# Gated delta-rule products: the widening of the gates moved from VectorE to POOL, their copy to ScalarE, and the block solver spread over the chunks

## The diff under test

POOL now widens the gates of every chunk, into four buffers instead of two; ScalarE copies the gates to `gall`; VectorE does neither. POOL's solver takes four heads in one operation instead of two, in 25 parts for each four heads (`shares(1150, 4)`), one part at every second chunk from chunk 40 on, so that it ends at chunk 140; the inverses are stored in the four chunks behind it. The load of the next `comp` waits for the matmul on the gates as before, by a count shifted by the two more buffers, and for ScalarE's copy (`kept`).

```diff
--- before.py
+++ after.py
@@ -1660,7 +1660,7 @@
         P = Pools(nc, ctx, "f")
         comp = [P.sb(f"comp{j}", [128, CKQ]) for j in range(JB)]
         bq = [P.sb(f"bq{u}", [128, 4, 2, 128]) for u in range(2)]
-        gu = [P.sb(f"gu{u}", [128, H, SUB]) for u in range(2)]
+        gu = [P.sb(f"gu{j}", [128, H, SUB]) for j in range(JB)]
         dec = [P.sb(f"dec{j}", [128, H, SUB]) for j in range(JB)]
         pk = [P.sb(f"pk{j}", [128, 2, H, 32]) for j in range(JB)]
         pq = [P.sb(f"pq{j}", [128, H, SUB]) for j in range(JB)]
@@ -1670,12 +1670,13 @@
         sums = [kq[u][hh][:].rearrange("p a b i -> p (a b i)") for u in range(2) for hh in range(2)] + [dsum[0][:]]
         total = g.total[:].rearrange("p (c s q) -> p c s q", s=2, q=4)
         c_in, p_out = P.sems("c_in", JB), P.sems("p_out", JB)
-        made, gu_ready = P.sem("made"), P.sem("gu_ready")
+        made, gu_ready, kept = P.sem("made"), P.sem("gu_ready"), P.sem("kept")
         b_in, r_out, solved, summed, gated = (P.sem(n) for n in ("b_in", "r_out", "solved", "summed", "gated"))
         tfull, tfree, dfull, dec_ready, dec_free = (P.sem(n) for n in ("tfull", "tfree", "dfull", "dec_ready", "dec_free"))
         kfull, kfree, p_ready, out_free = (P.sem(n) for n in ("kfull", "kfree", "p_ready", "out_free"))
         NB = NCH // JB
         FB = CG // JB
+        parts = shares(1150, 4)
         spans = [(0, 64), (64, 128), (128, NCH)]
 
         def steps(eng, step):
@@ -1708,7 +1709,8 @@
                     if more:
 
                         hold(sp, K, tfull, c * 2 + 2)
-                        hold(sp, K, dfull, c + 3)
+                        hold(sp, K, dfull, c + JB + 1)
+                        hold(sp, K, kept, c + 1)
                         load(c + JB, j)
                     if e:
                         leave(c - 1, (j - 1) % JB)
@@ -1751,16 +1753,35 @@
                 for j in range(0, 32, 8):
                     unit(pool, g, j)
 
-                pool.drain()
-                hold(pool, K, b_in, 128)
-                for h in range(0, H, 2):
-                    for m in range(31, 0, -1):
-                        take_off(pool, g.blocks, g.inverse, g.tmp, h, h + 2, m)
-                pool.drain().then_inc(solved, 1)
-                hold(pool, K, solved, 1)
-                for j in range(0, 32, 8):
-                    for q in range(2):
-                        pool.dma_start(inverses(inv, 0, q)[:, j:j + 8], g.inverse[halfs[q], j:j + 8].rearrange("p j h i -> p j (h i)")).then_inc(r_out, 16)
+
+                def widen(i, j):
+                    c = i * JB + j
+                    hold(pool, K, c_in[j], (i + 1) * 16)
+                    hold(pool, K, dfull, c + 1)
+                    pool.tensor_tensor(gu[j][:], g.steps[:].unsqueeze(1).to_broadcast([128, H, SUB]),
+                                       comp[j][:, DECAY:DECAY + H].unsqueeze(2).to_broadcast([128, H, SUB]), ALU.mult)
+                    pool.drain().then_inc(gu_ready, 1)
+
+                with pool.Fori(0, FB + 2) as i:
+                    for j in range(JB):
+                        widen(i, j)
+                for c in range(JB * (FB + 2), NCH):
+                    widen(c // JB, c % JB)
+                    n = c - JB * (FB + 2)
+                    e = n - 4 * len(parts)
+                    if e < 0 and n % 2 == 0:
+                        if n == 0:
+                            hold(pool, K, b_in, 128)
+                        k = n // 2
+                        h = 4 * (k // len(parts))
+                        for m in parts[k % len(parts)]:
+                            take_off(pool, g.blocks, g.inverse, g.tmp, h, h + 4, m)
+                    elif 0 <= e < 4:
+                        if e == 0:
+                            pool.drain().then_inc(solved, 1)
+                            hold(pool, K, solved, 1)
+                        for q in range(2):
+                            pool.dma_start(inverses(inv, 0, q)[:, 8 * e:8 * e + 8], g.inverse[halfs[q], 8 * e:8 * e + 8].rearrange("p j h i -> p j (h i)")).then_inc(r_out, 16)
                 hold(pool, K, r_out, 128)
                 for j in range(0, 32, 8):
                     unit(pool, g, j)
@@ -1801,7 +1822,7 @@
                     if a:
                         pe.wait_ge(gu_ready, c + 1)
                         pe.wait_ge(dec_ready, c + 1)
-                        pe.matmul(dsum[u][:], g.later[:], gu[u][:].rearrange("p h i -> p (h i)"), start=True, stop=True).then_inc(dfull, 1)
+                        pe.matmul(dsum[u][:], g.later[:], gu[j][:].rearrange("p h i -> p (h i)"), start=True, stop=True).then_inc(dfull, 1)
                 steps(pe, step)
                 pe.wait_ge(kfree, NCH + 2)
                 pe.wait_ge(dec_ready, NCH + 2)
@@ -1816,12 +1837,14 @@
             def _(act):
                 def step(i, j):
                     c, u = i * JB + j, j % 2
+                    act.wait_ge(c_in[j], (i + 1) * 16)
+                    act.activation(gall[:, bass.ds(c, 1), :].rearrange("p a h -> p (a h)"), comp[j][:, DECAY:DECAY + H], ACT.Copy).then_inc(kept, 1)
                     act.wait_ge(kfull, c + 1)
                     for n in range(2):
                         act.wait_ge(tfull, c * 2 + n + 1)
                         act.activation(bq[u][:, :, n, :], turned[n][:].rearrange("p (a b) -> p a b", a=4), ACT.Copy).then_inc(tfree, 1)
                     act.wait_ge(dec_free, c + 1)
-                    act.wait_ge(dfull, c + 3)
+                    act.wait_ge(dfull, c + JB + 1)
                     act.activation(dec[j][:], dsum[u][:].rearrange("p (h i) -> p h i", h=H), ACT.Exp).then_inc(dec_ready, 1)
                 with act.Fori(0, NB) as i:
                     for j in range(JB):
@@ -1839,7 +1862,7 @@
 
             @block.vector
             def _(dve):
-                for s, n in ((tfree, 2), (kfree, 2), (kfull, 2), (dfull, 2), (dec_ready, 2), (out_free, JB), (dec_free, JB)):
+                for s, n in ((tfree, 2), (kfree, 2), (kfull, 2), (dfull, JB), (dec_ready, 2), (out_free, JB), (dec_free, JB)):
                     dve.drain().then_inc(s, n)
                 dve.tensor_copy(g.later[:], K.later[:])
                 dve.tensor_copy(g.upto[:], K.upto[:])
@@ -1857,24 +1880,10 @@
                     dve.tensor_copy(g.uptoq[:, halfs[s]], g.upto[:, halfs[1 - s]])
                 dve.drain().then_inc(made, 1)
 
-                def prepare(i, j, c):
-
-                    u = j % 2
-                    dve.wait_ge(c_in[j], (i + 1) * 16)
-                    dve.wait_ge(dfull, c + 1)
-                    dve.tensor_copy(gall[:, bass.ds(c, 1), :].rearrange("p a h -> p (a h)"), comp[j][:, DECAY:DECAY + H])
-                    dve.tensor_tensor(gu[u][:], g.steps[:].unsqueeze(1).to_broadcast([128, H, SUB]),
-                                      comp[j][:, DECAY:DECAY + H].unsqueeze(2).to_broadcast([128, H, SUB]), ALU.mult).then_inc(gu_ready, 1)
-
                 blocks = lambda a: a.rearrange("p h (b i) -> p b h i", b=2)
 
-                def step(i, j, b, more):
+                def step(i, j, b):
                     c, u = i * JB + j, j % 2
-                    if more:
-                        if j + 1 < JB:
-                            prepare(i, j + 1, c + 1)
-                        else:
-                            prepare(i + 1, 0, c + 1)
                     if b:
                         d, w = (j - 1) % JB, 1 - u
                         dve.wait_ge(dec_ready, c + 2)
@@ -1890,15 +1899,12 @@
                         dve.nop().then_inc(kfree, 1)
                         dve.nop().then_inc(dec_free, 1)
 
-                prepare(0, 0, 0)
                 for j in range(JB):
-                    step(0, j, j >= 1, True)
-                with dve.Fori(0, NB - 2) as i:
+                    step(0, j, j >= 1)
+                with dve.Fori(0, NB - 1) as i:
                     for j in range(JB):
-                        step(i + 1, j, True, True)
-                for j in range(JB):
-                    step(NB - 1, j, True, j < JB - 1)
-                step(NB, 0, True, False)
+                        step(i + 1, j, True)
+                step(NB, 0, True)
                 dve.wait_ge(gated, len(spans))
                 go = keep[:, 1:NCH + 1]
                 dve.tensor_tensor(g.rest[halfs[1]], g.rest[halfs[1]], go[halfs[1]].unsqueeze(2).to_broadcast([SUB, NCH, H]), ALU.mult)
```

## What the kernel has to compute

```python
def _forward(h, Wq, Wgate, Wk, Wv, Wb, Wa, A_log, dt_bias, Wg, o_norm_weight, Wo):
    scores = jax.nn.softmax((h @ Wgate).astype(jnp.float32), axis=-1)
    rw, sel = jax.lax.top_k(scores, TOPK)                 # 2 of 4 memories for each token
    ...
    q = _l2norm(_silu(h @ Wq).reshape(Bs, Ls, H, DK))
    k = _l2norm(_silu(h @ Wk).reshape(Bs, Ls, H, DK))
    v = _silu(h @ Wv).reshape(Bs, Ls, H, DV)
    beta = jax.nn.sigmoid(h @ Wb)
    g = -jnp.exp(A_log) * jax.nn.softplus((h @ Wa).astype(jnp.float32) + dt_bias)
    ...
    def step(S, x):
        qt, kt, vt, bt, gt = x
        S = S * jnp.exp(gt)[..., None, None]
        kv = jnp.einsum('bhk,ebhkv->ebhv', kt, S)
        delta = (vt[None] - kv) * bt[..., None]
        S = S + kt[None, :, :, :, None] * delta[..., None, :]
        ot = jnp.einsum('bhk,ebhkv->ebhv', qt * scale, S)
        return (S, ot)
    ...
x = x + _L0_gnn_ref(_layernorm(x, axis=-1), src, dst, deg, ...)
x = x + _L0_ffn_ref(_layernorm(x, axis=-1)[None], ...)[0]
x = x + _L1_gnn_ref(_layernorm(x, axis=-1), edge_index, ...)
x = x + _L1_ffn_ref(_layernorm(x, axis=-1)[None], ...)[0]
```

## Where the time went without the edit

| what | value |
| --- | --- |
| time, median of 3 | 7212.51 us (7204.47 to 7217.73) |
| profiled execution: time, span | 7212.37 us, 7210.8 us |
| products stage: first and last start of the widening (L1866) | 3990.9 and 4653.0 us |
| solver on POOL in that stage: first operation starts, last ends | 4156.9 and 4447.2 us |
| L1881 (mask of the decays, VectorE) at 4500 to 4640 us, POOL idle | 684 ns |
| L1865 (copy of the gates, VectorE) in the same stretch | 172 ns |
| L2100, a 128x512 f32 multiplication by a broadcast operand on POOL | 1112 ns |
| matmuls of one chunk, and VectorE's busy time of 4500 to 4600 us | 42, 76.97 us |
| stretches with 126 and 92 matmuls in 20 us | 4130 to 4150 and 4460 to 4480 us |

### One profiled run, no edit

One profiled execution on the slowest core, in us unless ns is written; L12 is line 12 of the kernel. 1 busy time (PEld: TensorE's weight loads), 2 busy tenths in 40 slices (PEclk: granted clock), 3 DMA queues, 4 the chain that ended last, 5 costly groups with the idle time before them and its releaser, 6 DMA issues. The chain is left out here.

```text
span 7210.8 us, 149593 instructions
## 1 busy us (share of the span) xinstructions
PE 6378.0 (88%) x48274; PEld 3814.7 (53%) x48274; DVE 4018.8 (56%) x10301; ACT 2121.4 (29%) x4078; POOL 2271.9 (32%) x1461
## 2 busy tenths in 40 slices
PE   3998999999966799979999776788888889897999
PEld 1444444444422455534444444577878788785444
DVE  3775444444343445467666677654555555454655
ACT  1332111111111112111111444454544545453222
POOL 2552000000067000012222086075665657112431
PEclk8998999999988899989999999987888878888999
DMA  8875333323158667545554877845555565545664
GB/s 212 178 168 150 104 98 96 99 92 98 34 121 170 156 171 183 152 154 179 177 174 166 262 240 249 268 132 158 140 150 149 142 157 134 150 132 152 187 176 130
DMA packets 848561, 1124.97 MB, mean 156 GB/s; under 512 B 456881, under 2 KB 502841, under 8 KB 845834
## 3 DMA queue, kind: packets, MB, share of 16 engines
q1 hardware_dynamic: 624218, 782.52, 38.7%
q0 software_dynamic: 220576, 318.70, 16.6%
q10 hardware_dynamic: 3600, 22.06, 1.1%
HBM read 615.25 MB, written 506.89 MB: 156 GB/s over the span
## 5 line engine op out<-in xcount | busy, mean ns | idle before, releaser
L1540 PE MATMUL e_proj<-e_w,e_feat 128*125 128x512 f32 x1920 | 828.8, 595 | 32.6 <-DMA e_feat<-h3T 16.6
L1540 PEld LDWEIGHTS e_proj<-e_w,e_feat 128*125 128x125 f32 x1920 | 361.9, 189 | 498.3 <-issue 481.4
L1915 POOL TENSOR_TENSOR kg_tmp<-kg_blocks,kg_inverse 128x480 f32<-128x480 f32 (+30 forms) x248 | 483.5, 1949 | 194.7 <-DMA kg_blocks<-bk 155.4
L1917 POOL TENSOR_TENSOR kg_inverse<-kg_inverse,kg_tmp 128x480 f32<-128x480 f32 (+30 forms) x248 | 513.1, 2069 | 35.3 <-issue 0.6
L2318 DVE SCALAR_TENSOR_TENSOR c_S<-c_S,kg_total,c_sg 128x64 f32<-128x64 f32 x1280 | 273.6, 276 | 404.3 <-PE c_sg L2188 404.1
L2310 DVE TENSOR_TENSOR c_U<-c_uw,c_us 64x512 f32<-64x512 f32 x320 | 219.1, 685 | 399.9 <-PE c_us L2177 399.5
L2100 POOL TENSOR_TENSOR c_X<-c_comp,kg_gamma 128x512 f32<-128x512 f32 x160 | 177.9, 1112 | 831.1 <-DMA c_comp<-rows 811.5
L2200 PE MATMUL c_banks<-c_X,c_td 128*128 128x128 f32 x2560 | 417.8, 330 | 17.7 <-POOLq L2101 15.5
L2177 PE MATMUL c_us<-c_S,c_wq 64*128 64x64 f32 x5120 | 415.5, 308 | 11.5 <-issue 7.1
L1577 POOL DMA_INDIRECT rows<-e_row,e_ix x160 | 223.7, 1398 | 603.2 <-DVEq L1628 382.8
L2200 PEld LDWEIGHTS c_banks<-c_X,c_td 128*128 128x128 f32 x2560 | 384.9, 238 | 33.6 <-issue 20.6
(11 more groups left out here) (370 smaller groups left out, 11932.6 us busy)
## 6 DMA issues: line engine op xcount, KB each, us to landing
f_comp<-rows SPq DMA_DIRECT2D x160, 516.0 KB
c_comp<-rows SPq DMA_DIRECT2D x160, 516.0 KB
table<-k_zero POOLq DMA_DIRECT2D x42, 1024.0 KB, 7.0
bk<-f_pk SPq DMA_DIRECT2D x160, 256.0 KB
aq<-f_pq SPq DMA_DIRECT2D x160, 256.0 KB
c_X<-rows SPq DMA_DIRECT2D x160, 256.0 KB
c_qk<-aq SPq DMA_DIRECT2D x160, 256.0 KB
orows<-c_O SPq DMA_DIRECT2D x320, 128.0 KB, 3.3
```

The costliest lines, as they stand in the source:

```text
L1540: m = pe.matmul(proj[g % 2][j][:], feat[u][:, k, g * R:(g + 1) * R], wt[:, j, k, :], start=(k == 0), stop=(k == KC - 1))
L1915: eng.tensor_tensor(t, B[:, 0:m, h0:h1, m:m + 1].to_broadcast(shape), r[:, m:m + 1, h0:h1, m:32].to_broadcast(shape), ALU.mult)
L1917: eng.tensor_tensor(r[:, 0:m, h0:h1, m:32], r[:, 0:m, h0:h1, m:32], t, ALU.subtract)
```

## On the chip

The edit saved 0.55% of the run time.

The changed kernel takes 7175.83 us (median; 7158.96 to 7181.91) against 7212.51 us, a ratio of 0.9945 with an interval of 0.993 to 0.996: about 37 us faster. The profiled execution took 7175.83 us, its span is 7174.2 us.

What follows compares the result with a forecast made beforehand. VectorE was taken to pace the products stage; about 15 us gained in 60 chunks without solver work and 5 to 15 in the 100 with it, in all 25 to 30, gave 7184 us, range 7148 to 7214.

Steps and rivals of the forecast that it cites:

- That four heads in one operation matter: POOL's solver in the products stage: half the operations, about 0.3 us fixed each, cut the solve from 290 to about 250 us.
- VectorE as the bound of the middle: 100 chunks with solver work: VectorE waits behind POOL operations twice as long, decays 2.0 us, needs about 4.05; taken 4.1 us.
- the stalls left as they were: 100 chunks with solver work: some 25 us of gather and store stalls, within the 440 us of the kernel before, stay.
- Chunks without the solver: First 40 and last 20 chunks of the products stage: 3.3 us each instead of 3.57, gaining about 15 us.
- ScalarE's copy is hidden: Products stage: the gate copy moved to ScalarE costs no time, as ScalarE has over 1 us of slack.

## Looking back

### Why the prediction was right, and which of its terms were missized

**The main cause.** VectorE set the pace of each chunk in the kernel before, 3.6 us with POOL idle and about 4.6 us beside POOL's solver; the change takes about 0.85 us of work a chunk off it. The products stage then runs at TensorE's pace, 2.96 us a chunk, and beside the solver at POOL's, 3.78 us. Shown: with the solver's operations left out, the kernel before ran at 3.6 us from the gather of the blocks on (stage 598.4 us for 661.5) and the changed kernel at 2.96 us with TensorE busy 270 of 270 us (stage 529.6 us for 612.1); and with only the copy of 172 ns taken off VectorE, the kernel before went from 3.59 to 3.43 us a chunk ahead of the solver. The direction and the time, forecast at 7184 us in a range of 7148 to 7214, were right; 7175.83 us came.

**How much of that is luck.** The forecast was a gain of 25 to 30 us. The stretches in which the change was meant to gain brought 81.6 us: 54.5 beside the solver, 27 in the chunks without it. Against that stood 32 us of costs inside the stage that the prediction did not have, and 12.8 us outside it in the two profiled executions. So the gains were put some 53 us too small, and 45 us of things left out cancelled most of it. That the time came within 8 us of the forecast is in good part luck.

**That four heads in one operation matter.** Right. The prediction took the solve from 290 to about 250 us of POOL's time, by 0.3 us fixed an operation, and POOL's sum with the widening to 3.9 us a chunk; it measured 3.78. With two heads in one operation, in 12 parts for each two heads and the rest as changed, the stage took 658.0 us instead of 612.1 and the kernel 7203.96 us (ratio 1.0007 to before). That is at most 0.37 us for each of the 124 operations more, and 0.32 by POOL's own stretch (408.3 us with 94 widenings for 374.3 us with 98). Without this part of the change the gain is gone: the widening, the copy and the spread solver by themselves only exchange VectorE for POOL as the bound beside the solver.

**VectorE as the bound of the middle: missed.** The prediction had the multiplication by the mask at 2.0 us behind POOL's longer operations, VectorE at 4.05 us a chunk, and so 4.1 us where POOL alone needed 3.9. It took 1331 ns, less than the 1400 of before; POOL has the widening (1.04 to 1.13 us) between its longer operations now, though no run shows that this is the reason. VectorE had idle time beside the solver, 64.4 us of 300 ahead of that multiplication alone, and the matmul on the gates waited for POOL's drain 39 times. POOL waited for no other engine from the first operation of its solver to the last. With two heads the multiplication fell to 995 ns and the stage grew by 45.9 us: that VectorE's waits set the middle is refuted, POOL's own sum sets it. The middle 90 chunks gained 54.5 us, where 5 to 15 were given for the 100 chunks with the stalls left as they were.

**Chunks without the solver: missized.** The prediction took 3.3 us for them and a gain of 15 us. They ran at 2.96 us; chunks 0 to 40 and 150 to 159 gained 27 us. TensorE's three groups leave no gap between them at all, and the DMA engines went to 341 to 356 GB/s, where a share of 0.86 at 291 GB/s had looked near the bound.

**Costs that the prediction did not have.** Three, about 32 us in all. POOL copied the unit blocks for 7.4 us before it widened for the first time, and TensorE waited 8.06 us; with the copies moved behind chunk 39 it waited 1.12 us and the stage took 605.5 us. Chunks 40 to 50, where POOL now waits 19.9 us for the gathered blocks with the next widening behind that wait, took 58.5 us instead of 54.3. And chunks 140 to 150 took 55.9 us instead of 36.4: POOL stood 6.4 to 8.4 us behind each of the four pairs of stores, with the widening behind it. TensorE waited 18.4 us for widened gates there; most of the rest is its clock, which read 0.50 (1.2 GHz) behind such a wait, so that the matmul on the gates took 2.07 us instead of 1.12. Not all of that is new, as the kernel before has its own slow group of ten at the stores (53.6 us for chunks 100 to 110, with neighbours at 46.0 and 37.5). With the pairs four chunks apart the stage took 604.7 us instead of 612.1: at two of the pairs two or three widened chunks stood ready and TensorE waited 0.34 us at most; at the other two only one did, and it waited 6.13 and 6.70 us. The prediction had these stalls stay as they were, and did not ask what would stand behind them on POOL.

**ScalarE's copy is hidden: right.** It takes 206 ns, and TensorE was busy all the time beside it. Alone on ScalarE, with the widening left on VectorE, it made the kernel 0.9978 of before (0.9969 to 0.9988), the stage 635.9 us.

**The waits of VectorE beside POOL.** The trace shows which operations wait: the multiplication by the mask, whose two inputs both lie in SBUF, went from 684 to 1400 ns, the copy of the gates from 172 to 456; the products, which read PSUM and one input in SBUF, took 419 and 413 ns (keys and queries) both with and without POOL. The Trainium skill, page "SBUF — State Buffer", section "Who interferes with whom", states that a VectorE instruction with two SBUF inputs contends with a GpSimd instruction that reads SBUF, and one with at most one SBUF input and outside the two-port modes does not; the trace agrees for the mask (1400 for 684 ns) and for the products (419 ns in both). The widening, with two SBUF inputs as well, took only 719 ns beside POOL (684 without) while it stood behind the copy, and 982 once the copy was gone. The same section calls the shared pair of ports an exclusive lock that is held for the whole instruction, by which the wait should grow with the length of POOL's operations. Between the changed kernel with two heads and with four it did (995 and 1331 ns); but the kernel before, with two heads and nothing between them, had 1400 ns, so the length alone does not give the wait.

**What stays open.** The stage became 49.4 us shorter and the time 36.7. The two profiled executions differ by 12.8 us outside the stage, in unchanged code. Over the eight traces of this study that part takes 6538 to 6562 us. The unchanged recurrence takes 1865.6 to 1874.0 us in the five kernels that widen on POOL and 1856.7 to 1866.1 in the three that do not; TensorE is busy 1678 to 1690 us in it in the five, 1669 to 1683 in the three, at a granted clock of 0.82 to 0.83. With one trace of each kernel this is a hint, and its cause is not known. It fits the times: in each kernel with the copy on ScalarE the ratio shows 8 to 13 us less gain than the stage does, while the kernel before without its solver shows 61 us by the ratio and 63 by the stage. Whether the unchanged part pays for the change was not settled.

### What to carry to other kernels

Before work is moved from the fullest engine to one that looks free, count what the receiving engine does in that very stretch, fixed cost per operation included, and take the new pace as the largest of the engines' sums; here POOL's sum (widening and solver) decided, and doubling the size of its operations was worth the whole gain. Then read the receiving engine's queue in program order: set-up copies, waits for other data and stores that used to stand in nobody's way now stand ahead of work that every chunk waits for. A stage left without one of its parts is a cheap way to see each pace by itself.

### What the runs showed of the hardware

- A pair of stores from POOL's queue, issued in 1.1 to 1.2 us, was followed by 6.4 to 8.8 us in which POOL went no further than one widening. In the kernel before, eight such stores were issued in 4.4 us and landed 19.3 us later, with nothing behind them. The Trainium skill, page "DMA: Bandwidth & Descriptors", section "SWDGE vs HWDGE vs iDMA", states that the descriptors of a DMA issued from GpSimd are computed by its own cores; that would have POOL busy behind the issue. The waits of 8.38, 6.83 and 6.91 us fit this, but no run here separates it from the drain behind the widening.
- A wait behind POOL moves to the next VectorE operation: with the gate copy gone, the widening behind it took 982 ns instead of 719.
- The widening, a 128x512 multiplication, takes 684 ns on VectorE with POOL idle, and 1043 ns on POOL without its solver, while VectorE works. 124 operations more on POOL, each with its drain, cost 0.32 to 0.37 us each.
- At 2.96 us a chunk the core's DMA engines moved 356 GB/s with a share of 1.01, and TensorE still had no gap in 270 us.
- Behind a wait of 6.6 us TensorE's granted clock was 0.50 (1.2 GHz), and the two matmuls on the gates took 2.07 us instead of 1.12; over the 41 us of the four pairs of stores it was 0.71.
